# Six PSUM banks instead of two for the projections of the opening

**Profiler page.** The page is one execution under the profiler, slowest core; times in us unless marked ns, Lnnn a source line. Parts: engine busy times, 40 slices in busy tenths (PEclk is TensorE's granted clock), DMA queues, the critical chain, the costliest instruction groups (busy, mean ns, idle before and its releaser), DMA issues. The chain is left out here.

```text
span 1809.8 us, 42402 instructions
## 1 busy us (share of the span) xinstructions
PE 1663.9 (92%) x15046; PEld 1165.8 (64%) x15046; DVE 1315.1 (73%) x3073; ACT 1199.5 (66%) x2733; POOL 1255.7 (69%) x1349
## 2 busy tenths in 40 slices
PE   1899999999999999999999999999952899999997
PEld 0456666666666666666666666665641779999996
DVE  4677788787878777787777787877745786666664
ACT  2587877877777877777787778776753554444443
POOL 5388777777778888887888878876774244554443
PEclk9999999999999999999999999999975899999999
DMA  4167776777658777766676667755777432232231
GB/s 142 33 140 138 147 148 138 150 147 144 142 126 152 143 139 152 148 134 129 144 147 135 145 129 148 133 105 100 150 148 228 130 78 44 49 48 48 48 48 14
DMA packets 597272, 217.62 MB, mean 120 GB/s; under 512 B 536914, under 2 KB 587904, under 8 KB 596684
## 3 DMA queue, kind: packets, MB, share of 16 engines
q1 hardware_dynamic: 581532, 198.24, 52.5%
q0 software_dynamic: 15536, 16.67, 5.7%
HBM read 67.72 MB, written 16.83 MB: 47 GB/s over the span
## 5 line engine op out<-in xcount | busy, mean ns | idle before, releaser
L524 POOL TENSOR_TENSOR p_parts<-p_space,p_parts 112x487 f16<-112x487 f32 x512 | 559.7, 1116 | 138.3 <-ACT p_parts L662 137.6
L653 ACT ACTIVATE p_space<-scores_ps,shift 112x487 f32<-112x487 f32 x508 | 335.6, 665 | 9.5 <-POOL p_parts L524 6.2
L708 ACT ACTIVATE k_hi<-proj_ps 128x488 fp32r<-128x488 f32 x256 | 148.1, 579 | 270.6 <-PE proj_ps L1122 270.5
L878 DVE TENSOR_SCALAR_CACHE_REDUCE passed<-scores_ps 112x487 f16<-112x487 f32 x502 | 302.3, 659 | 24.5 <-PE scores_ps L1146 24.3
L953 DVE SCALAR_TENSOR_TENSOR v_sb<-proj_ps,v_sb 128x512 f16<-128x512 f32 (+1 forms) x256 | 176.8, 691 | 139.4 <-ACT v_sb L722 138.5
L662 ACT ACTIVATE p_parts<-p_space 112x487 f16<-112x487 f32 x512 | 276.4, 608 | 0.0
L758 ACT ACTIVATE o_space<-scores_ps,b_sb,undo 128x256 f32<-128x256 f32 x280 | 139.7, 560 | 193.4 <-PE scores_ps L1276 186.5
L628 POOL DMA_INDIRECT out_dram<-pt_space,ot_space x70 | 113.6, 1623 | 189.2 <-ACT pt_space L768 165.4
L947 DVE TENSOR_TENSOR k_lo<-proj_ps,k_hi 128x488 fp32r<-128x488 f32 x256 | 169.4, 662 | 92.9 <-ACT k_hi L708 92.5
L1177 PE MATMUL pv_ps<-v_sb,pt_space 128*128 128x128 f16 x2048 | 218.4, 221 | 8.1 <-DVE o_space L999 6.2
L1122 PE MATMUL proj_ps<-kv_hi,wkv_hi 128*128 128x488 f16 x512 | 191.8, 375 | 36.0 <-POOL kv_lo L551 13.5
(11 more groups left out here) (231 smaller groups left out, 3567.3 us busy)
## 6 DMA issues: line engine op xcount, KB each, us to landing
w_part<-in_L_ffn_w_dram SPq DMA_DIRECT2D x64, 256.0 KB
arena<-in_L_ffn_w_dram SPq DMA_DIRECT2D x28, 512.0 KB, 5.1
ctx_sb<-in_ctx_dram SPq DMA_DIRECT2D x32, 375.0 KB
pt_space<-p_parts SPq DMA_TRANSPOSE x256, 4.0
x_sb<-in_x_dram SPq DMA_DIRECT2D x32, 112.0 KB
res_sb<-in_x_dram SPq DMA_DIRECT2D x32, 112.0 KB
out_dram<-x_sb SPq DMA_DIRECT2D x32, 112.0 KB, 2.8
xn_dram<-xn_sb SPq DMA_DIRECT2D x32, 112.0 KB, 2.0
```

What stands on the lines that cost most here:

```text
L524: pool.tensor_tensor(p_parts[0:LQ, p % PS, h, 1, 0:LK], p_f[0:LQ, p % 2, h, 0:LK], p_parts[0:LQ, p % PS, h, 0, 0:LK], ALU.subtract).then_i ...
L653: act.activation(p_f[0:LQ, p % 2, h, 0:LK], score_bank(p, h)[0:LQ, 0:LK], ACT.Exp, bias=shift[0:LQ, p // 2 % 2, n:n + 1], scale=-1.0, accu ...
L708: act.activation(k_hi[:, j], ps[:, 0:LKP], ACT.Copy).then_inc(kq_high, 1)
L878: dve.tensor_scalar(passed_of(p, h), score_bank(p, h)[0:LQ, 0:LK], P_SHIFT, None, ALU.add, ALU.min, accum_out=shift[0:LQ, p // 2 % 2, n:n ...
```

**Timings so far.**

| | before |
|---|---|
| median of three runs | 1811.77 us |
| the profiled execution | 1811.51 us |
| its span | 1809.8 us |
| TensorE busy over the span | 1663.9 us (92%) |
| VectorE, ScalarE, GpSimd busy | 73%, 66%, 69% |
| first matmul of the first K product starts at | 41.59 us |
| VectorE's split of the Q weights (L869), in the opening | 50.06 us, for 2.32 us |
| VectorE's split of the output weights (L873), in the opening | 66.15 us, for 2.34 us |
| TensorE busy from 41.5 to 72.0 us | 25.64 of 30.50 us |
| TensorE busy from 300 to 1200 us | 881.75 of 900 us |

**Computes.**

```python
lat = layer_norm(_layernorm(x), ln_l_g, ln_l_b)         # 32 x 112 x 256
kv_in = concatenate([layer_norm(ctx, ln_m_g, ln_m_b), lat], axis=1)   # 32 x 487 x 256
q = lat @ Wq
k, v = split(kv_in @ Wkv, 2, axis=-1)                   # 16 heads of 64
attn = softmax(einsum('bhid,bhjd->bhij', q, k) / 8)
x = x + tanh(g_xattn) * (einsum('bhij,bhjd->bhid', attn, v) @ Wout)
x = x + tanh(g_ffn) * experts(_layernorm(x))            # top 2 of 8
```

**Patch.** The units of the steps before step 0 rotate through six banks, the four of the scores and then the two of before. From step 0 on they alternate between `proj_ps0` and `proj_ps1` as before. `take` waits for the unit that last had the same bank. Ahead of the first scores, TensorE waits until the last unit in each of the four score banks is evacuated; these are units 18 to 21, the last of them the second Q product of batch 0.

```diff
+OPENING_UNITS = sum(len(units_of(t)) for t in STEPS if t < 0)
+
+def unit_bank(n):
+    return n % 6 if n < OPENING_UNITS else 4 + n % 2
+
+BANK_BEFORE = {n: max((m for m in range(n) if unit_bank(m) == unit_bank(n)), default=None) for n in range(len(UNITS))}
+SCORE_BANKS_LAST = [max(n for n in range(OPENING_UNITS) if unit_bank(n) == bank) for bank in range(4)]
...
+        def unit_ps(n):
+            return (scores_ps + proj_ps)[unit_bank(n)]
+
         def unit_ready(kind, index):
             n = UNIT_NUMBER[kind, index]
-            return n + 1, proj_ps[n % 2]
+            return n + 1, unit_ps(n)
...
+            def evacuated(n):
+                old, i = UNITS[n]
+                if old in ("K", "Q"):
+                    pe.wait_ge(kq_low, kq_count(old, i))
+                elif old == "V":
+                    pe.wait_ge(v_low, i + 1)
+                else:
+                    pe.wait_ge(kv_affine, i + 1)
+
             def take(kind, index):
                 n = UNIT_NUMBER[kind, index]
-                if n >= 2:
-                    old, i = UNITS[n - 2]
-                    ...
-                return proj_ps[n % 2]
+                if BANK_BEFORE[n] is not None:
+                    evacuated(BANK_BEFORE[n])
+                return unit_ps(n)
...
+                    if t == 0:
+                        for n in SCORE_BANKS_LAST:
+                            evacuated(n)
                     if 2 <= t <= LAST_PAIR:
                         pe.wait_ge(exp_done, 2 * t)
```

**Outcome.** The kernel needs nearly the same time, 0.22% less.

The changed kernel takes 1807.38 us (median of 18 runs, 1806.05 to 1810.97) against 1811.47 us before (18 runs, 1807.73 to 1815.03). The ratio is 0.9978, with a 95% interval of 0.9972 to 0.9984: 4.1 us less by the medians, 2.9 to 5.1 us by the interval.

A forecast was written before the change was run, and what follows sets the result against it. TensorE was taken as the limit, held by two banks. Stops of 5.5 to 6 us less about 1.5 for the added one leave 4.0 to 4.7; 1811.8 less 4.4 gives 1807.4 us, between 1805.4 and 1810.6.

The forecast's parts named there:

- The size of the stops: TensorE before the first scores: waits of 4.4 us plus lost matmul overlap, estimated to cost 5.5 to 6 us.
- The splits: VectorE's weight splits of 2.32 and 2.34 us before the first scores: delay a bank's evacuation, but fit in six banks' slack.
- the two long stops: TensorE's waits of 1.9 and 1.5 us before the first scores, said to stand behind VectorE's weight splits.
- the added stop: Ahead of the first scores: they wait until the last Q product, now in a score bank, is evacuated; about 1.5 us lost.
- The carry to the end: After the first scores: TensorE 92% busy, order unchanged, so the earlier start should last, some perhaps given back in the first batch.
- The rival: VectorE's and ScalarE's work sets last Q's evacuation at 74.7 us; scores 1.5 us late, 1813.3 us; no separate chance given.

**Why the prediction was right, and where it was not.**

**The time.** The forecast was 1807.4 us, between 1805.4 and 1810.6; the kernel takes 1807.38 us, 4.1 us less than before. That the middle was met so closely is luck, as two terms of its sum were off (below); by these terms, 5.5 to 6 us less 1.5, 4.0 to 4.5 us should stay, where it says 4.0 to 4.7. The main cause is the one forecast: with two banks TensorE stopped before the first scores until VectorE had evacuated the unit two before, and with six it does not. With the old waits put back in the opening alone, on the same six banks, the way from the first K product to the first scores took 34.56 us instead of 27.60, and the kernel 1814.72 us, 1.0014 times the time before instead of 0.9978.

**The size of the stops was too low.** The prediction had them at 5.5 to 6 us, an estimate from 4.4 us of waits and the overlap of two matmuls that each stop ends. Laid beside the changed kernel, which has the same matmuls in the same order, the gaps in the kernel before are 6.6 us longer from the thirteenth matmul to the last one ahead of the scores. Of these, 5.2 us lie at the five gaps for which the profile lists a wait. There the prediction was right in kind: a matmul that lasts 0.38 us is followed 0.22 us later by the next when nothing is in the way, and 1.86 us later at the stop that the waits count as 1.49. The Trainium skill (TensorE: Matmul & The Clock Gate, part 2, "What happens when you issue a matmul") says that the drain of one matmul overlaps the fill of the next; the 0.38 and 0.22 us agree. The other 1.3 us, for which the prediction gave no reason, lie at changes of bank where the profile lists no wait of TensorE, as between these two rows of the kernel before, 0.52 us apart:

```profile
58.77 0.37 PE L1122 MATMUL proj_ps<-kv_hi,wkv_lo 128*128 128x488 f16 x1
59.29 0.39 PE L1122 MATMUL proj_ps<-wkv_hi,kv_hi 128*128 128x512 f16 x1
```

With six banks these gaps are gone too. With the old waits put back on six banks the stops cost 7.0 us (34.56 - 27.60), 0.4 us more than in the kernel before; the reason for that is not shown.

**The splits were only part of the cause.** The prediction put the two long stops down to VectorE's splits of the Q and output weights, 2.32 and 2.34 us. With two banks and both splits cut to a sixteenth, the first scores came only 1.9 us earlier (29.75 us behind the first K product instead of 31.61): a stop of 1.49 us shrank to 0.16 and one of 1.36 us went, but a unit just behind then waited 0.64, and a stop of 1.00 us was untouched. The larger part is that two banks are too few for an evacuation through ScalarE, then VectorE: it takes about 1.3 us (0.58 and 0.67 us for a K product), about as long as the six matmuls of the unit in the other bank (0.21 us each), which by this sum leaves nothing for other work of VectorE or for a short unit in that bank. With both splits short, six banks instead of two brought the first scores from 29.75 to 26.80 us behind the first K product. That six banks hide the splits was right: with six banks and short splits the ratio is 0.9977, and 0.9978 with whole ones. The Trainium skill (Perfetto Trace Analysis, "Matmuls") advises that independent matmul groups rotate through PSUM banks, so that the evacuation of one overlaps the next group. Two banks did rotate here, and TensorE still lost 6.6 us; with six it waited only at the added stop.

**The added stop was right.** It was put at about 1.5 us, because the last Q product lies in a score bank and the first scores wait for its evacuation. The trace shows 1.59 us, and 1.7 us with the overlap that it ends. With the rotation shifted by two, so that this product lies in a projection bank, the stop is 0.31 us, the scores start 26.19 us behind the first K product instead of 27.60, and the ratio is 0.9957.

**A loss was not foreseen and hid the error.** In the profile of the changed kernel the first matmuls of TensorE stay 0.42 us apart until 46.08 us, where in the profile before they are 0.22 us apart from 44.37 us on, as if the clock rose later. From the first matmul to the thirteenth it is 4.88 us instead of 3.99, a loss of 0.9 us. So the sum of the prediction (5.5 to 6, less 1.5) came to the 4.0 us measured between these two profiles by two errors that cancel: 6.6 us of stops, less 1.7 for the added stop, less 0.9. The medians of 18 runs are 4.1 us apart; whether the clock rose late in the other executions of the changed kernel is not known.

**The carry to the end was right.** At the first pair the changed kernel is 4.15 us ahead and near the last pairs, 1230 us later, 4.44 us. TensorE is busy for 881.8 of 900 us from 300 to 1200 us in both, which is 98% and more than the 92% of the prediction, a share of the whole span; that fits a shift of its start that moves the rest. The rival, that VectorE and ScalarE set the end of the opening and the kernel takes 1813.3 us, falls: the second Q product was evacuated at 68.99 us (68.31 + 0.68), not at 74.73.

**What to carry to other kernels.**

While a stage leaves PSUM banks empty, lend them to the stage that is running: rows of a matmul that sat idle behind the evacuating engine's operation tell what it may bring, and the lost overlap of two matmuls and the gaps at changes of bank without a listed wait come on top (4.4 us of waits were 6.6 us here). Choose the rotation so that the last unit in a lent bank is not the last unit of all, or the owner waits for it. Removing a long operation from a ring of two buffers can bring less than its stop, since the next buffer then becomes the wait: here two splits with stops of 1.49 and 1.36 us brought 1.9 us.

**What the runs showed of the hardware that was not expected.**

**The clock in the opening.** TensorE stood idle for 13.47 us ahead of the first K product, and its first matmuls are twice as far apart as later ones, which reads as the lower of its two clock levels (1.2 instead of 2.4 GHz); the profile's column of the granted clock shows 1.00 for this stretch all the same. In the profile before, the matmuls are 0.22 us apart from 44.37 us on:

```profile
44.00 0.53 PE L1122 MATMUL proj_ps<-wkv_hi,kv_hi 128*128 128x512 f16 x1
44.37 0.38 PE L1122 MATMUL proj_ps<-wkv_lo,kv_hi 128*128 128x512 f16 x1
44.59 0.38 PE L1122 MATMUL proj_ps<-wkv_hi,kv_lo 128*128 128x512 f16 x1
```

In that of the changed kernel they were still 0.42 apart until 46.08 us:

```profile
44.38 0.63 PE L1140 MATMUL scores_ps<-wkv_lo,kv_hi 128*128 128x512 f16 x1
44.80 0.63 PE L1140 MATMUL scores_ps<-wkv_hi,kv_lo 128*128 128x512 f16 x1
45.23 0.63 PE L1140 MATMUL scores_ps<-wkv_hi,kv_hi 128*128 128x512 f16 x1
45.66 0.63 PE L1140 MATMUL scores_ps<-wkv_lo,kv_hi 128*128 128x512 f16 x1
46.08 0.50 PE L1140 MATMUL scores_ps<-wkv_hi,kv_lo 128*128 128x512 f16 x1
46.42 0.37 PE L1140 MATMUL proj_ps<-kv_hi,wkv_hi 128*128 128x488 f16 x1
```

From 44.38 to 46.42 us that is 2.04 us for five matmuls, where five at 0.216 us take 1.08: 0.96 us more. The kernel before has one longer gap there, so that the difference of the two is 0.9. The idle time ahead is 13.47 or 13.48 us in all seven profiles and does not part them. Of the five profiles with six banks, the rise came late in three (the changed kernel, the rotation shifted by two, the old waits put back in the opening alone) and early in two, so six banks do not force it; it came early in both profiles with two banks. Whether the change makes it likelier stays open, with one profile of each kernel.

**GpSimd stretched a split.** VectorE's split of the output weights took 3.40 us in the changed kernel and 2.34 before. GpSimd was in an operation from 62.14 us and in the next, of 1.11 us, to 63.82; VectorE began at 62.56:

```profile
62.14 0.61 POOL L588 TENSOR_TENSOR norm_sb<-x_sb,moments 112x256 f32<-112x256 f32 x1
62.71 1.11 POOL L565 TENSOR_TENSOR kv_lo<-kv_f,kv_hi 128x488 f16<-128x488 f32 x1
```

The 1.06 us more are about the length of that second operation. With the rotation shifted by two the split began 0.15 us ahead of the same operation and took 3.41 us. With the old waits put back in the opening it began at 68.68 us, as GpSimd's operation was ending, and took 2.34 us. The Trainium skill (SBUF — State Buffer, "SBUF: two separate sides") says that a VectorE operation with two SBUF inputs and a GpSimd operation that reads SBUF share a port pair under an exclusive lock, so that one fully blocks; these rows agree. It cost nothing visible: with the splits cut short on six banks the stop in front of the scores was the same 1.60 us.

**A wait that is already satisfied has a price on a busy TensorE.** On six banks, the old wait for the unit two before was added once to every unit and once to the units of the opening alone. Behind the opening it repeats a wait that has just been met. The first of these two kernels had 557 instructions more (42975 - 42418) and took 5.6 us longer from the first pair to the same late pair (1235.2 against 1229.6 us): by my estimate about 10 ns for each.
